# Row attention on 32 images: the statistics product in one piece, and the probabilities moved from GpSimd to VectorE

**Profile.** The page is one execution under the profiler, slowest core; times in us unless marked ns, Lnnn a source line. Parts: engine busy times, 40 slices in busy tenths (PEclk is TensorE's granted clock), DMA queues, the critical chain, the costliest instruction groups (busy, mean ns, idle before and its releaser), DMA issues.

```text
span 253.4 us, 11506 instructions
## 1 busy us (share of the span) xinstructions
PE 233.6 (92%) x4567; PEld 193.5 (76%) x4567; DVE 207.9 (82%) x473; ACT 204.5 (81%) x355; POOL 215.4 (85%) x364
## 2 busy tenths in 40 slices
PE   8757879999999999999999999989999998999791
PEld 4335657888888888887888888878888887878681
DVE  1737888999897888998899989878998987877880
ACT  2427997899988889888899999878898888898532
POOL 7155887999998999999999999979999997998571
PEclk9799999999999999999999999999999999999999
DMA  3930015334565655455555555555455563333654
GB/s 114 362 135 3 4 23 124 96 96 106 183 189 179 189 164 169 151 184 163 145 186 184 185 186 186 170 160 149 129 174 180 184 187 104 106 109 106 228 211 168
DMA packets 42629, 38.43 MB, mean 152 GB/s; under 512 B 34000, under 2 KB 34384, under 8 KB 42576
## 3 DMA queue, kind: packets, MB, share of 16 engines
q1 hardware_dynamic: 41856, 37.50, 47.0%
q10 hardware_dynamic: 720, 0.20, 0.3%
HBM read 16.97 MB, written 16.78 MB: 133 GB/s over the span
## 4 chain that ended last, share of the span: by engine, by line
PE 80%; DVE 6%; issue 4%; POOL 4%; DMA 2%; SPq 2%; ACT 1%; ACTq 0%; DVEq 0%; POOLq 0%
PE xT_ps L455 11%; PE vr_ps L551 10%; PE s_ps L514 8%; PE to_ps L535 6%; PE to_ps L481 6%; PE to_ps L536 5%; PE to_ps L537 5%; PE to_ps L484 5%; PE vr_ps L503 5%; PE vr_ps L501 5%; PE vr_ps L502 5%; PE to_ps L482 5%; PE stat_ps L465 3%; PE vr_ps L427 2%; DMA probT<-packed 2%
## 5 line engine op out<-in xcount | busy, mean ns | idle before, releaser
L277 POOL TENSOR_TENSOR X_lo<-X,X_hi 128x512 f16<-128x512 f32 x64 | 74.1, 1158 | 1.7 <-ACT X_hi L361 1.7
L620 DVE BATCH_NORM_STATS2 records<-xT_ps 128x6 f32<-128x512 f32 x64 | 44.3, 695 | 18.6 <-PE xT_ps L455 16.4
L381 ACT ACTIVATE V_hi<-vr_ps 128x512 f16<-128x512 f32 x64 | 38.9, 607 | 18.7 <-PE vr_ps L503 18.4
L311 POOL TENSOR_SCALAR resT<-u,o_scale,mean_var 128x512 f32<-128x512 f32 x64 | 50.0, 783 | 4.6 <-DVE u L711 1.8
L711 DVE SCALAR_TENSOR_TENSOR u<-to_ps,o_shift,X 128x512 f32<-128x512 f32 x64 | 46.7, 734 | 3.6 <-PE to_ps L537 3.4
L372 ACT ACTIVATE t<-to_ps,h_col,t_scale 128x512 f32<-128x512 f32 x64 | 49.1, 775 | 0.0
L535 PE MATMUL to_ps<-probT,V_hi 128*128 128x128 f16 x256 | 47.1, 220 | 1.9 <-DMA probT<-packed 1.5
L536 PE MATMUL to_ps<-probT,V_hi 128*128 128x128 f16 x256 | 46.6, 218 | 0.0
L537 PE MATMUL to_ps<-probT,V_lo 128*128 128x128 f16 x256 | 46.5, 218 | 0.0
L503 PE MATMUL vr_ps<-w_hi,X_lo 128*128 128x128 f16 x256 | 46.2, 219 | 0.0
L501 PE MATMUL vr_ps<-w_hi,X_hi 128*128 128x128 f16 x256 | 46.1, 219 | 0.0
(11 more groups left out here) (78 smaller groups left out, 485.0 us busy)
## 6 DMA issues: line engine op xcount, KB each, us to landing
x_tok<-in_x SPq DMA_DIRECT2D x32, 512.0 KB, 4.2
out_x<-res SPq DMA_DIRECT2D x32, 512.0 KB, 3.2
probT<-packed SPq DMA_DIRECT2D x120, 32.0 KB, 2.4
w_in<-in_L_conv_wq ACTq DMA_DIRECT2D x1, 64.0 KB, 3.7
w_in<-in_L_conv_wk ACTq DMA_DIRECT2D x1, 64.0 KB, 3.5
w_in<-in_L_conv_wv ACTq DMA_DIRECT2D x1, 64.0 KB, 3.0
b_in<-in_L_conv_bk ACTq DMA_DIRECT2D x1, 0.5 KB, 3.2
b_in<-in_L_conv_bv ACTq DMA_DIRECT2D x1, 0.5 KB, 2.9
```

Source lines behind the costliest of these rows:

```text
L277: nc.gpsimd.tensor_tensor(X_lo[:, n % HB, half(h)], X[:, n % XB, half(h)], X_hi[:, n % HB, half(h)], ALU.subtract).then_inc(Xlo_ready, 1)
L311: nc.gpsimd.tensor_scalar(by_row[:, rows], u[:, n % UB, half(h)].rearrange("p (h j q) -> p h j q", j=TILES, h=ROWS // 2), o_scale[:], mean ...
```

**Starting point.**

- median of 3 runs: 253.31 us (253.1 to 254.64)
- profiled execution, its own time: 255.09 us
- span of the profiled execution: 253.4 us
- TensorE (PE) busy: 233.6 us, 92%
- GpSimd (POOL) busy: 215.4 us, 85%
- VectorE (DVE) busy: 207.9 us, 82%
- ScalarE (ACT) busy: 204.5 us, 81%
- share of PE in the chain that ended last: 80%
- granted TensorE clock, mean: 0.991

**Reference program.**

```python
# x: (32, 32, 32, 128) float32; L0_conv_*: three 128x128 weights, three biases
def _L0_conv_ref(x, wq, bq, wk, bk, wv, bv):
    q = jnp.einsum('bhwc,cf->bhwf', x, wq) + bq
    k = jnp.einsum('bhwc,cf->bhwf', x, wk) + bk
    v = jnp.einsum('bhwc,cf->bhwf', x, wv) + bv
    attn = jnp.einsum('bhwc,bhvc->bhwv', k, q)
    attn = jax.nn.softmax(attn, axis=-1)
    out = jnp.einsum('bhwv,bhvc->bhwc', attn, v)
    return out * x

def _gn(v, G=32, eps=1e-05):          # group norm: 32 groups of 4 channels
    B_, H_, W_, C_ = v.shape
    g = v.reshape(B_, H_, W_, G, C_ // G)
    m = jnp.mean(g, axis=(1, 2, 4), keepdims=True)
    s = jnp.var(g, axis=(1, 2, 4), keepdims=True)
    return ((g - m) / jnp.sqrt(s + eps)).reshape(v.shape)

x = x + _L0_conv_ref(_gn(x), L0_conv_wq, L0_conv_bq, L0_conv_wk, L0_conv_bk, L0_conv_wv, L0_conv_bv)
```

**Modification.** The statistics product is one product on all 128 columns instead of four on 32. The scaled sums on GpSimd go, and the factor PS moves into the product that makes the probabilities; that product moves from GpSimd to VectorE, between the second `moments` and `spread_out`, as a `scalar_tensor_tensor`. `spread_out` becomes a `scalar_tensor_tensor` with the factor 1.0.

```diff
@@ pool
-            def sum_scaled(n):
-                pool.wait_ge(rsum_done, done(n))
-                nc.gpsimd.tensor_scalar(rsum_ps[:, n % SB], rsum[:, n % SB], 1.0 / PS, None,
-                                        ALU.mult).then_inc(rsumps_done, 1)
-
-            def probabilities(n):
-                pool.wait_ge(rinv_done, done(n))
-                nc.gpsimd.tensor_tensor(
-                    prob[:, n % SB], E[:, n % SB],
-                    rinv[:, n % SB].rearrange("p (n o) -> p n o", o=1).broadcast_to([P, TILES, ROW]),
-                    ALU.mult).then_inc(prob_ready, 1)
...
             for i in STEPS:
                 std(i + 2)
                 p_low(i - 1)
-                sum_scaled(i)
                 result(i - 3, 0)
-                probabilities(i)
                 result(i - 3, 1)
@@ tensor: statistics
-                for q in range(QUADS):
-                    part = slice(q * ROW, (q + 1) * ROW)
-                    mm = nc.tensor.matmul(stat_ps[part, 0:GC * STATS], samegroup[:, part],
-                                          spread[:, n % XB].rearrange("p j k -> p (j k)"),
-                                          start=True, stop=True)
-                mm.then_inc(stat_ready, 1)
+                nc.tensor.matmul(stat_ps[:, 0:GC * STATS], samegroup[:], spread[:, n % XB].rearrange("p j k -> p (j k)"),
+                                 start=True, stop=True).then_inc(stat_ready, 1)
@@ vector: spread_out
-                nc.vector.tensor_tensor(
+                nc.vector.scalar_tensor_tensor(
                     spread[:, n % XB],
-                    records[:, n % XB].rearrange("p (o k) -> p o k", o=1).broadcast_to([P, GC, STATS]),
+                    records[:, n % XB].rearrange("p (o k) -> p o k", o=1).broadcast_to([P, GC, STATS]), 1.0,
                     member[:].rearrange("p (j o) -> p j o", o=1).broadcast_to([P, GC, STATS]),
-                    ALU.mult).then_inc(spread_done, 1)
+                    ALU.mult, ALU.mult).then_inc(spread_done, 1)
@@ vector: inverse, probabilities
-                dve.wait_ge(rsumps_done, done(n))
-                nc.vector.reciprocal(rinv[:, n % SB], rsum_ps[:, n % SB]).then_inc(rinv_done, 1)
+                dve.wait_ge(rsum_done, done(n))
+                nc.vector.reciprocal(rinv[:, n % SB], rsum[:, n % SB]).then_inc(rinv_done, 1)
+
+            def probabilities(n):
+                dve.wait_ge(rinv_done, done(n))
+                nc.vector.scalar_tensor_tensor(
+                    prob[:, n % SB], E[:, n % SB], PS,
+                    rinv[:, n % SB].rearrange("p (n o) -> p n o", o=1).broadcast_to([P, TILES, ROW]),
+                    ALU.mult, ALU.mult).then_inc(prob_ready, 1)
...
                 inverse(i - 1)
                 moments(i + 2, 1)
+                probabilities(i - 1)
                 spread_out(i + 2)
                 transpose_p(i - 2)
```

More of the change, by code:

```diff
@@ L128, in row_attention_kernel @@
         rsum = sb("rsum", [P, SB, TILES])
-        rsum_ps = sb("rsum_ps", [P, SB, TILES])
         rinv = sb("rinv", [P, SB, TILES])
@@ L166, in row_attention_kernel @@
         s_ready, smax_done, centred_done = sem("s_ready"), sem("smax_done"), sem("centred_done")
-        E_ready, rsum_done, rsumps_done, rinv_done = (
-            sem("E_ready"), sem("rsum_done"), sem("rsumps_done"), sem("rinv_done"))
+        E_ready, rsum_done, rinv_done = sem("E_ready"), sem("rsum_done"), sem("rinv_done")
         prob_ready, Phi_ready, Plo_ready, PT_ready = (
@@ L278, in x_low @@
                                         X_hi[:, n % HB, half(h)], ALU.subtract).then_inc(Xlo_ready, 1)
-            def sum_scaled(n):
-                if not real(n):
-                    return
-                pool.wait_ge(rsum_done, done(n))
-                nc.gpsimd.tensor_scalar(rsum_ps[:, n % SB], rsum[:, n % SB], 1.0 / PS, None,
-                                        ALU.mult).then_inc(rsumps_done, 1)
-            def probabilities(n):
-                if not real(n):
-                    return
-                pool.wait_ge(rinv_done, done(n))
-                nc.gpsimd.tensor_tensor(
-                    prob[:, n % SB], E[:, n % SB],
-                    rinv[:, n % SB].rearrange("p (n o) -> p n o", o=1).broadcast_to([P, TILES, ROW]),
-                    ALU.mult).then_inc(prob_ready, 1)
             def p_low(n):
@@ L682, in inverse @@
                     return
-                dve.wait_ge(rsumps_done, done(n))
-                nc.vector.reciprocal(rinv[:, n % SB], rsum_ps[:, n % SB]).then_inc(rinv_done, 1)
+                dve.wait_ge(rsum_done, done(n))
+                nc.vector.reciprocal(rinv[:, n % SB], rsum[:, n % SB]).then_inc(rinv_done, 1)
+            def probabilities(n):
+                if not real(n):
+                    return
+                dve.wait_ge(rinv_done, done(n))
[3 more added lines that the diff above has]
+                    ALU.mult, ALU.mult).then_inc(prob_ready, 1)
             def transpose_p(n):
```

**Effect.** The kernel now needs 9.9% more time.

The changed kernel takes 278.62 us (median of 4 runs, 277.86 to 279.12), beside 253.34 us for the kernel before in the same comparison: a ratio of 1.099, with a 95% interval of 1.095 to 1.104. The profiled execution has a span of 276.6 us, where it was 253.4 us.

What follows compares the result with a forecast made beforehand. The prediction took TensorE as the bound, at 6.88 us a step. About 0.2 us of waiting less 0.1 us gained made +0.1 us a step, about +3 us over 32 steps: 256 us, range 249.5 to 261.5.

Steps and rivals of the forecast that it cites:

- Bound of the steady part: Steady part: TensorE bounds it, the chain of waits running through it almost without a break, 6.88 us a step.
- The gain of the one product: Statistics on TensorE: one product takes 0.11 to 0.22 us against 0.22, gaining 0 to 0.11 us a step.
- The cost of the probabilities on VectorE: VectorE, between second moments and spread: the moved product adds 0.42 us, just fitting into about 0.5 us idle a step.
- TensorE's wait for the spread: TensorE before the statistics: spread ends 0.42 us later, at about 150.62, so TensorE waits about 0.1 to 0.2 us a step.
- GpSimd's freed time: GpSimd: lost work lies off the chain; on the faster side, 0.8 us freed removes remaining breaks, helping give about 250 us.

**Why the prediction was wrong.**

**The main cause.** The change makes the kernel 25 us slower because the spread on VectorE gets stuck behind GpSimd's X_lo (the low fp16 part of the normalised image) in nearly every step, and TensorE waits for the spread before it can make the statistics. The spread took 1087 ns on average where it had taken 0.21 us; TensorE's idle time ahead of the statistics, put down to the spread, was 26.8 us over the run, where before it was 3.7; a step went from 6.88 to 7.81 us, and the spread was held (1.00 us or more) for 28 of the 32 images, where before it had been for one: 27 x 0.93 = 25 us, as much as the medians differ by. The 0.93 us of a step are the wait for the spread, 0.84 us, and 0.42 us of the chain for the statistics product instead of 0.22, less what the product behind it saves, 0.06 us instead of 0.17. With all of the change kept and only GpSimd's X_lo held back until the spread was made, the spread took 202 ns, a step 6.84 us and the kernel 252.96 us, 0.995 of the kernel before (0.991 to 0.999).

**How the collision comes about.** In one step, read as an example, the probabilities on VectorE start at 150.15 us. X_lo on GpSimd starts 0.17 us later and has to wait: it takes 1.25 us, where alone it takes 1.16. When the probabilities are done X_lo goes first, and the spread, next in VectorE's order, starts at 150.47, waits until X_lo ends at 151.57 and is itself done at 151.63. Which instructions can be held shows in the traces: the probabilities (two inputs in SBUF) took 0.79 us instead of 0.41 when they started inside an X_lo, and 0.88 us beside GpSimd's resT (which scales and shifts the gated output); the gate on VectorE, which multiplies the attention's output by X (one large input in PSUM, one in SBUF), took 0.70 us in the changed kernel with no X_lo beside it, and 0.71 us in the kernel with X_lo held back, where it started 0.14 us after X_lo. The Trainium skill, page "SBUF — State Buffer", section "Who interferes with whom", states this: a VectorE instruction with two SBUF inputs contends with a GpSimd instruction that reads SBUF, and the one that issues second blocks until the first has finished. The trace agrees for X_lo: beside it the spread took 1.16 us instead of 0.21 and ended 0.06 us after it.

**Bound of the steady part: held before, changed after.** The prediction took TensorE as the bound, with 6.88 us a step. That was so before: the chain of waits ran through it for 80% of the span and through VectorE for 6%. After the change it is 64% and 28%.

**The gain of the one product: about the right size, for the wrong reason.** It was put at 0 to 0.11 us a step, with 0.1 in the sum, from a shorter product. With the product and the three-operand spread changed and the probabilities left on GpSimd, the kernel took 250.16 us (ratio 0.983, 0.977 to 0.989), and a step 6.75 us instead of 6.88. The product itself took 0.21 us of the chain against 0.22, so it is hardly shorter; the gain lies in the product behind it, 0.06 us against 0.17, which the prediction did not look at. That the size came out was luck.

**The cost of the probabilities on VectorE: right by itself.** 0.42 us was forecast, 407 ns was measured without the collision and 445 ns on average in the changed kernel, where one of 13 was held for 0.5 us.

**TensorE's wait for the spread: this step failed.** The prediction added the 0.42 us of the moved product to the spread's end and reckoned 0.1 to 0.2 us of waiting a step, as if the spread kept its 0.21 us wherever it stood. With the collision the wait was 26.8 us in all, 0.84 us in the step read above, with 1.16 us for the spread. The spread's 0.21 us had been read from a place in the order where GpSimd's instruction did not hold it, and was carried to a place where X_lo did. Without the collision the reckoning was even high: with X_lo held back the spread started 0.94 us after the second moments instead of 0.73, so 0.21 us later and not 0.42. That kernel took 252.96 us, 2.8 us more than the one with the probabilities on GpSimd, 0.09 us a step, and the statistics took 0.29 us of its chain against 0.21.

**GpSimd's freed time: taken for harmless, and it was not.** The prediction put what GpSimd loses at nothing, as work off the chain, and named the freed time only as a possible gain. With its probabilities gone, GpSimd stood idle until X_hi was ready (15.9 us of such waits over the changed kernel, 1.7 us before, and 1.7 us with the probabilities left on GpSimd), so X_lo began as early as X_hi let it, which was in the middle of the probabilities. Before, GpSimd's own work stood ahead of X_lo, and it began at 150.65, after the spread, which had ended at 150.20 (timeline of the kernel before, GpSimd):

```profile
149.87 0.81 POOL L311 TENSOR_SCALAR resT<-u,o_scale,mean_var 128x512 f32<-128x512 f32 x1
150.65 1.16 POOL L277 TENSOR_TENSOR X_lo<-X,X_hi 128x512 f16<-128x512 f32 x1
```

Counted from the start of the second moments, X_lo began 0.60 us earlier (0.79 us instead of 1.39) and the spread 0.21 us later (0.94 instead of 0.73). No run freed GpSimd without putting the probabilities on VectorE, so the shares of the two in the collision are not shown.

**The three-operand form: no effect.** With the spread alone put back to two operands the kernel took 277.29 us and the spread 1088 ns.

**What to carry to other kernels.**

Before work moves between VectorE and GpSimd, list the VectorE instructions with two inputs in SBUF and see in the timeline which GpSimd instruction will run beside each: a short one on the critical path can cost the length of the long one, here 0.2 us turned into 1.16. An engine that is relieved starts its next instruction earlier, and that instruction has to be placed too. One more wait, which holds the long instruction until the short one is done, was enough here to take back about 25 us; GpSimd had idle time to spare, with 75% of the span busy in that kernel.

**What the runs showed of the hardware that I had not expected.**

- A GpSimd instruction that waits for VectorE gets its turn between two VectorE instructions that stand back to back: X_lo, begun 0.17 us after the probabilities, ran before the spread that followed them, and so it was for 27 of the 32 images.
- The recorded starts do not always tell who waits. In the kernel before, the spread started 0.12 to 0.13 us after GpSimd's resT in most steps and took 0.21 us as if alone; it was resT that took longer, 0.81 us instead of the 0.77 us that it takes with no spread beside it. With spread and probabilities swapped, a spread that started 0.13 us after X_lo took 1.09 us. By the rule of the Trainium skill ("SBUF — State Buffer", "Who interferes with whom") and the recorded starts, the spread should have been held behind resT too; the measurement says that it was not. Whether the kind of GpSimd instruction makes the difference, or how far a recorded start on GpSimd lies ahead of its first read, was not tried.
- Four fp32 products, each on a quarter of the columns, together take as much of the chain as one on all columns (0.22 and 0.21 us), but the fp16 product behind the four takes 0.17 us instead of 0.06.
